# Windowed attention: two of the four evictions of the values move from ScalarE to VectorE, behind its residual addition

## The chip, the core and the metric

The kernel runs on one core of a Trainium2 chip. The metric is the device time of one execution, in microseconds (us). The core's engines run side by side, each through its own queue in order, and wait for one another by semaphores: TensorE (PE; its weight loads are shown apart as PEld), VectorE (DVE), ScalarE (ACT), GpSimd (POOL) and SyncE (SP), which issues most of the transfers. Matmuls write PSUM, which is divided into eight banks; DVE and ACT read PSUM and write SBUF, the working memory. Both memories have 128 partitions.

## The reference, cut to what matters

Four blocks are computed one after the other on an input of 16 images, 28 by 28 pixels, 32 channels: window attention, a state space block, a triangle product and a recurrence. The change lies in the first one alone:

```python
x = x + _L0_conv_ref(_gn(x), w_qkv, b_qkv, w_proj, b_proj)     # block 1, then blocks 2 to 4
...
# _L0_conv_ref, windows of 7 x 7 pixels, 4 heads of 8 channels
qkv = win @ w_qkv + b_qkv
q, k, v = (qkv[0], qkv[1], qkv[2])
attn = jnp.einsum('whnd,whmd->whnm', q, k) * scale
attn = jax.nn.softmax(attn, axis=-1)
out = jnp.einsum('whnm,whmd->whnd', attn, v)
out = out @ w_proj + b_proj
```

## The kernel before

The 128 partitions hold four images of 32 channels each, and four such groups of images follow one another in the free dimension. A group has four strips of 7 rows, so the attention runs through 16 strips (`NS`), 0 to 15. A strip holds four windows for each image. Every engine has its own function for one step s of this pipeline (`pe_att`, `act_att`, `dve_att`), and each is written so that step s works on several strips at once. PE's step s, in order:

1. `transposes(0)` of the exponentials of strip s−1, then `scores(0)` and `scores(1)` of strip s (L1143), then `transposes(1)` (L1181);
2. the queries and keys of strip s+1 (L1219, L1220), then `transposes(2)` and `transposes(3)`;
3. `project` of strip s−2 (L1163), which waits for DVE's AO;
4. the values of strip s+1 (L1235), written into bank 5 or 6 by turns;
5. `av` of strip s−1: the product of attention and values (L1194), and the sums of the softmax (L1202).

The transposes use the same banks 5 and 6, four to a step by turns. So `transposes(1)` of step s overwrites the bank that held the values for strip s, and waits until they have been evicted.

ACT's step s evicts the four groups of transposes (`turned_out`, PT, L691), adds the biases to queries and keys (Qw L708, Ks L713), takes the exponentials (Pr, L700), evicts the values into `Vst` with four activations of 64 partitions by 128 elements (L732), and turns the sums into reciprocals by a logarithm and an exponential (den, L739 and L741). The values go to `Vst[:, np_]`, the buffer that `av` of the same step reads for the strip before; their eviction therefore waits for `av_r` besides `v_r`.

DVE's step s takes the maxima of the first two groups of scores (mx, L1837), subtracts them (Ts, L1843), multiplies the attended values of strip s−2 by the reciprocals (AO, L1849), takes maxima and subtracts for the last two groups, and adds the projection to X (L1862), the residual addition. Between its steps DVE prepares the weights of later blocks and the statistics and normalization of images: `shaped` behind step 1, `tapped` behind step 2 (NB, L1781 and L1783), a normalization (XN, L1750) and `turned_weights` (TB, L1788 to L1793) behind step 3, a normalization behind step 4, `gathered` behind step 5 (W, L1797 to L1801), `spread_out` behind step 6, `block_stats` behind step 10 (stats L1731, mv L1893), `projections` behind step 11, `padded` twice behind step 12 (XP, L1905). POOL masks the keys (Km, L462) and copies the windows (xw, L457).

The order on each engine is the order in which its function is written; there is no scheduler. Steps 3 and on run partly in loops of two steps (`Fori`).

Of the kernel before, what the change touches and what calls it, by code (L numbers as in the profile page):

```python
# [9 lines left out]
ACT = mybir.ActivationFunctionType  # L10
AX = mybir.AxisListType

P = 128
# [10 lines left out]
NH, HD = 4, 8  # L24
NW = W // WS
ST = WS * W
NS = N // ST
# [12 lines left out]
def build(nc, a, out):  # L40
    ctx = ExitStack()
    with ctx:
# [3 lines left out]
        def sem(name):  # L46
            return ctx.enter_context(nc.semaphore(name))
# [144 lines left out]
        s_ae = sem("s_ae")  # L192
        s_bv = sem("s_bv")
        s_tb = sem("s_tb")
        s_dl = sem("s_dl")
        s_mv = sem("s_mv")
        s_rs = sem("s_rs")
        s_xn = sem("s_xn")
# [109 lines left out]

        def image_z(b):
            return Zc[:, H * b:H * b + H, :]  # L310

        def columns(h):
            return slice(HT * h, HT * h + HT)
# [330 lines left out]
        def _(eng):  # L644
# [34 lines left out]
            def act_att(s, par, before_output=None):  # L679
# [40 lines left out]
                if nxt:  # L720
                    eng.wait_ge(v_r, s + 2)
                    if not fixed or s >= 1:
                        eng.wait_ge(av_r, s)
                    if fixed and s < 0:
                        eng.wait_ge(s_mk2, 3)
                    vb = banks[5 + (par + 1) % 2]
                    for u in range(2):
                        for o in range(2):
                            src = vb[64 * o:64 * o + 64, 0:2 * P].rearrange("p (m e q d) -> p m e q d", m=8, e=2, q=2)[:, :, :, u, :]
                            dst = Vst[64 * u:64 * u + 64, np_, o].rearrange("p v g e n -> p (v g) (e n)")  # L730
                            dst = bass.AP(dst.tensor, dst.offset + HD * u, [list(dst.ap[0]), [64, 8], [48, 2], [1, HD]])
                            ins = eng.activation(dst, src, ACT.Copy)  # L732
                        ins.then_inc(ring_r, 1)

                if before_output:
                    before_output()
# [369 lines left out]
        def _(eng):  # L1106
# [13 lines left out]
            def pe_att(s, par, early=None, late=None):  # L1120
# [48 lines left out]
                def transposes(g):  # L1169
                    eng.wait_ge(exp_r, 4 * (s - 1) + g + 1)  # L1170

                    if g == 0:
                        eng.wait_ge(ring_r, base if last else base - 2)
                    elif g == 1:
                        eng.wait_ge(ring_r, base)
                    else:
                        eng.wait_ge(ring_r, base + g - 1)
                    bk = banks[5 + (par + 1 + g) % 2]
                    for k in range(4):
                        pg = Pr[:, np_, g, 2 * k:2 * k + 2, :].rearrange("p h k -> p (h k)")  # L1180
                        ins = eng.transpose(bk[:, P * k:P * k + P], pg, ident[:, :])  # L1181
                    ins.then_inc(t_r, 1)
# [125 lines left out]
            def delta(b, h):  # L1308
                eng.wait_ge(c_["u"], 2 * b + h + 1)
                if h == 0:  # L1310
                    claim("delta", b)
                if b == 0:
                    eng.wait_ge(sub_r, 4 * NS)
                    if h == 0:
                        eng.wait_ge(s_dl, 1)
                eng.matmul(result("delta", b)[:, h, :], BD[:, U_DL, :], US[:, b, HT * h:HT * h + HT], start=True, stop=True).then_inc(p_["delta"], 1)

            def gate(b):
# [385 lines left out]
        def _(eng):  # L1704
# [119 lines left out]
            def dve_att(s, par):  # L1824
# [6 lines left out]
                def shifted(part):  # L1831
                    if not cur:
                        return
                    groups = (2 * part, 2 * part + 1)
                    eng.wait_ge(s_r, 2 * s + part + 1)
                    for g in groups:
                        eng.tensor_reduce(mx[:, g, :], banks[g][:, 0:392].rearrange("p (m k) -> p m k", k=WT), AX.X,  # L1837
                                          ALU.max).then_inc(max_r, 1)
                    for g in groups:
                        eng.wait_ge(max_r, 4 * s + g + 1)  # L1840
                        if not fixed or s >= 1:
                            eng.wait_ge(exp_r, 4 * (s - 1) + g + 1)
                        eng.tensor_tensor(Ts[:, g, :, :], banks[g][:, 0:392].rearrange("p (m k) -> p m k", k=WT),  # L1843
                                          bcast(mx[:, g, :], 2, WT), ALU.subtract).then_inc(sub_r, 1)

                def attended():
# [2 lines left out]
                    eng.tensor_tensor(windows(AO[:, par, :]), by_window(banks[7][:, 0:ST]),  # L1849
                                      by_window(den[:, :]), ALU.mult).then_inc(ao_r, 1)  # L1850

                shifted(0)
                if prv2:
                    attended()
                shifted(1)
                if prv2:
                    eng.wait_ge(pj_r, s - 1)
                    if fixed and s == NS - 1:
                        eng.tensor_copy(W4[:, U_DL, :], banks[4][:, 400:400 + C])
                        link(eng.tensor_tensor(vec[:, V_BZF:V_BZF + 1], vec[:, V_BZ:V_BZ + 1], banks[4][:, 400 + C:401 + C], ALU.add))  # L1860
                    xs = X[:, strip(s - 2)]
                    eng.scalar_tensor_tensor(xs, banks[4][:, 0:ST], vec[:, V_BP:V_BP + 1], xs, ALU.add, ALU.add).then_inc(x1_r, 1)  # L1862

            dve_att(0, 0)
            gn_mean(gn_stats(J - 1, J), 1, J)
            eng.wait_ge(s_bv, 1)
# [46 lines left out]
            padded(1, 1)  # L1913
            for s in (13, 14, 15):
                dve_att(s, s % 2)
            spread_weights(U_DL, U_CV).then_inc(s_dl, 1)
            selections()
            dve_att(16, 0)
            block_stats(2)
# [354 lines left out]
```

## Time and profile before

| | us |
|---|---|
| median of 3 runs (450.45 to 452.41) | 450.64 |
| the profiled execution | 454.63 |
| its span | 452.9 |
| attention, within the span | about 17 to 122 |

| busy in the span | us | share |
|---|---|---|
| PE (matmul) | 364.8 | 81% |
| PEld (weight load) | 240.1 | 53% |
| DVE | 327.6 | 72% |
| ACT | 295.5 | 65% |
| POOL | 176.9 | 39% |

The profile is that of one execution. A share of busy time is a mean over stages with different limits; what a change is worth in one stage is read from the waits of that stage. In rows of the timeline, times count from the start of the span, the second number is the duration of the group, xN counts its instructions, and brackets give the idle time of the engine just ahead and what ended it. A matmul of 32-bit numbers appears as two records.

### The profile page before, as it was taken

What the parts mean: (1) busy time and instruction counts of PE and PEld (TensorE: products, weight loads), DVE (VectorE), ACT (ScalarE), POOL (GpSimd) and SP (SyncE); (2) the same over time, 40 slices, a digit from 0 to 9 for tenths busy, and PEclk for the clock granted to TensorE, in tenths of its full rate; (3) what the DMA queues carried; (4) which work ended last, traced back from release to release, by engine and by line L of the source; (5) the groups of instructions that cost most, each with busy time, mean ns of one, the idle gap of its engine ahead of it and who ended that gap; (6) DMA issues with size and microseconds to landing.
All of it is one profiled execution on the core that took longest, in us unless ns stands there. A gap on an engine that the chain in (4) does not pass through costs nothing. (4 is left out here: it accounts for less than half of the span.)

```text
span 452.9 us, 10776 instructions
## 1 busy us (share of the span) xinstructions
PE 364.8 (81%) x3985; PEld 240.1 (53%) x3985; DVE 327.6 (72%) x603; ACT 295.5 (65%) x591; POOL 176.9 (39%) x149
## 2 busy tenths in 40 slices
PE   5699999999995959967766755568988979888885
PEld 5577777777652411522232312223674559877774
DVE  1779886887813977896999899995658866544443
ACT  2389899999856895697769746419884354333332
POOL 7134223321104259649937995764261400000000
PEclk9679999999998995897998858587899989999999
DMA  6110000005050400140000000000030001111111
GB/s 155 5 20 6 1 0 1 0 0 123 3 124 0 112 12 1 22 102 0 0 0 2 0 0 0 0 0 1 1 73 1 1 2 15 22 20 20 20 20 25
DMA packets 24447, 10.34 MB, mean 23 GB/s; under 512 B 20976, under 2 KB 22768, under 8 KB 24416
## 3 DMA queue, kind: packets, MB, share of 16 engines
q1 hardware_dynamic: 23624, 9.87, 10.9%
q8 instruction: 18, 0.29, 0.3%
q10 hardware_dynamic: 792, 0.07, 0.1%
q14 instruction: 13, 0.11, 0.1%
HBM read 2.00 MB, written 1.61 MB: 8 GB/s over the span
## 5 line engine op out<-in xcount | busy, mean ns | idle before, releaser
L1355 PE MATMUL pair<-BCf,sel 96*128 96x392 bf16 x128 | 39.2, 406 | 32.6 <-DVE Hs L1948 28.6
L493 POOL TENSOR_TENSOR YA<-YA,hC 128x784 f32<-128x784 f32 x27 | 51.7, 1915 | 33.0 <-DVE hC L1964 32.1
L1948 DVE TENSOR_TENSOR_SCAN Hs<-dA,pair 128x784 f32<-128x784 f32 x32 | 57.1, 1785 | 1.2 <-ACT dA L833 0.3
L462 POOL TENSOR_TENSOR Km<-Ks,mask 128x784 f32<-128x784 f32 x16 | 24.1, 1507 | 69.5 <-ACT Ks L713 69.5
L1355 PEld LDWEIGHTS pair<-BCf,sel 96*128 96x128 bf16 x128 | 10.8, 107 | 72.0 <-issue 70.2
L1837 DVE TENSOR_REDUCE mx<-pair 128x8 f32<-128x392 f32 x64 | 32.9, 556 | 19.6 <-PE pair L1143 19.5
L1941 DVE TENSOR_TENSOR pair<-DU,pair 128x784 f32<-128x784 f32 x32 | 31.2, 974 | 12.5 <-PE pair L1355 12.1
L1181 PE MATMUL pair<-ident,Pr 128*128 128x128 f32 x256 | 38.6, 284 | 0.5 <-ACT Pr L700 0.5
L1181 PEld LDWEIGHTS pair<-ident,Pr 128*128 128x128 f32 x256 | 29.1, 144 | 11.5 <-issue 9.6
L1652 PE MATMUL pair<-hst,BD 128*128 128x112 f32 x168 | 26.4, 294 | 9.5 <-DVE hst L2237 8.5
L833 ACT ACTIVATE dA<-DL,Aneg 128x784 f32<-128x784 f32 x32 | 29.0, 940 | 6.9 <-DVE Hs L1948 6.8
L1843 DVE TENSOR_TENSOR Ts<-pair,mx 128x392 f32<-128x392 f32 x64 | 32.8, 553 | 0.0
L1091 ACT ACTIVATE gates<-pair 128x224 f32<-128x224 f32 x28 | 10.0, 357 | 34.9 <-PE pair L1652 34.9
L691 ACT ACTIVATE PT<-pair 128x392 f32<-128x392 f32 x64 | 29.8, 496 | 4.4 <-PE pair L1181 3.6
L700 ACT ACTIVATE Pr<-Ts 128x392 f32<-128x392 f32 x64 | 31.4, 548 | 1.6 <-DVE Ts L1843 0.8
L2224 DVE SCALAR_TENSOR_TENSOR prods<-gates 128x112 f32<-128x112 f32 x28 | 7.7, 275 | 32.6 <-ACT gates L1091 32.6
L1652 PEld LDWEIGHTS pair<-hst,BD 128*128 128x128 f32 x168 | 21.5, 196 | 13.9 <-DVE hst L2237 13.5
L1291 PE MATMUL pair<-SX,W 96*32 96x392 f32 x192 | 23.0, 593 | 5.5 <-ACT BCf L802 5.5
L1964 DVE TENSOR_TENSOR hC<-Hs,pair 128x784 f32<-128x784 f32 x27 | 25.6, 950 | 1.4 <-PE pair L1355 1.4
L1640 PE MATMUL pair<-XN,BD 128*128 (+1 forms) x168 | 25.1, 286 | 1.8 <-ACT XN L1071 1.8
L478 POOL TENSOR_TENSOR BCf<-BCf 64x784 f32<-64x784 f32 x8 | 11.9, 1486 | 28.0 <-ACT BCf L802 28.0
L1640 PEld LDWEIGHTS pair<-XN,BD 128*128 128x128 f32 x168 | 21.3, 194 | 2.3 <-ACT XN L1071 2.3
(260 smaller groups left out, 909.5 us busy)
## 6 DMA issues: line engine op xcount, KB each, us to landing
SX<-XP SPq DMA_DIRECT2D x48, 112.2 KB
XT<-in_x SPq DMA_DIRECT2D x4, 392.0 KB, 6.7
out<-Os SPq DMA_DIRECT2D x28, 56.0 KB, 1.8
AD<-Aa SPq DMA_DIRECT2D x4, 196.0 KB
NB<-in_L_conv_x_proj_w SPq DMA_DIRECT2D x4, 3.0 KB
DW<-in_L_conv_dw SPq DMA_DIRECT2D x4, 1.1 KB
W<-in_L_conv_w_qkv ACTq DMA_DIRECT2D x1, 48.0 KB
vec<-in_L_conv_b_qkv ACTq DMA_DIRECT2D x3, 0.5 KB
```

Source lines behind the costliest of these rows:

```text
L493: eng.tensor_tensor(y, y, hC[:, n % NHC, :], ALU.add).then_inc(g_ya, 1)
L691: eng.activation(PT[:, g].rearrange("p a b (o q) -> p (a b o) q", o=2), banks[5 + (par + 1 + g) % 2][:, :].rearrange("p (m k) -> p m k", k ...
L700: eng.activation(Pr[:, par, g, :, 0:WT], Ts[:, g, :, :], ACT.Exp).then_inc(exp_r, 1)
L833: eng.activation(dA[:, n % NA, :], DL[:, c % 2, :], ACT.Exp, scale=Aneg[:, n:n + 1]).then_inc(a_da, 1)
L1181: ins = eng.transpose(bk[:, P * k:P * k + P], pg, ident[:, :])
L1355: ins = eng.matmul(SPREAD[s][:, columns(h)], sel[:, n, :], upper(BCf[:, c % 2, s, columns(h)]), start=True, stop=True)
L1640: eng.matmul(zb[k].rearrange("p (b n) -> p b n", b=J), BD[:, U_X + k, :], xt, start=False, stop=False, skip_group_check=True)
L1652: ins = eng.matmul(zb[k], BD[:, U_M + k, :], hst[:, 1 - par, :], start=False, stop=True, skip_group_check=True)
L1837: eng.tensor_reduce(mx[:, g, :], banks[g][:, 0:392].rearrange("p (m k) -> p m k", k=WT), AX.X, ALU.max).then_inc(max_r, 1)
L1843: eng.tensor_tensor(Ts[:, g, :, :], banks[g][:, 0:392].rearrange("p (m k) -> p m k", k=WT), bcast(mx[:, g, :], 2, WT), ALU.subtract).then_ ...
L1941: eng.tensor_tensor(SPREAD[0], DU[:, c % 2, :], SPREAD[0], ALU.mult).then_inc(v_b, 1)
L1948: eng.tensor_tensor_scan(Hs[:, n % 2, :], dA[:, n % NA, :], SPREAD[0], 0.0, ALU.mult, ALU.add).then_inc(v_s, 1)
```

## The change

A new helper `values_in(eng, np_, o, bank)` issues the two evictions whose source is partitions 64·o to 64·o+63 of the bank: one into the lower half of the partitions of `Vst` (u = 0), one into the upper (u = 1). ACT calls it with o = 0 and raises `ring_r` by 2 once. DVE calls it with o = 1, as two copies, at the end of its step, behind the residual addition and ahead of what stands between the steps, and raises the new semaphore `v_e`. `transposes(1)` waits for `v_e` besides `ring_r`. DVE gets a step −1, which consists of these copies for strip 0 alone. To make room for `v_e`, the semaphore `s_dl` is dropped, and PE's first delta product in block 2 waits for `s_sel`, which DVE raises some instructions later.

```diff
+        def values_in(eng, np_, o, bank):
+
+            for u in range(2):
+                src = bank[64 * o:64 * o + 64, 0:2 * P].rearrange("p (m e q d) -> p m e q d", m=8, e=2, q=2)[:, :, :, u, :]
+                dst = Vst[64 * u:64 * u + 64, np_, o].rearrange("p v g e n -> p (v g) (e n)")
+                dst = bass.AP(dst.tensor, dst.offset + HD * u, [list(dst.ap[0]), [64, 8], [48, 2], [1, HD]])
+                ins = eng.activation(dst, src, ACT.Copy) if eng is nc.scalar else eng.tensor_copy(dst, src)
+            return ins
...
-                    vb = banks[5 + (par + 1) % 2]
-                    for u in range(2):
-                        for o in range(2):
...
-                            ins = eng.activation(dst, src, ACT.Copy)
-                        ins.then_inc(ring_r, 1)
+                    values_in(eng, np_, 0, banks[5 + (par + 1) % 2]).then_inc(ring_r, 2)
...
                     elif g == 1:
                         eng.wait_ge(ring_r, base)
+                        if not last:
+                            eng.wait_ge(v_e, s + 1)
...
-                        eng.wait_ge(s_dl, 1)
+                        eng.wait_ge(s_sel, 1)
...
+                def values():
+
+                    eng.wait_ge(v_r, s + 2)
+                    if not fixed or s >= 1:
+                        eng.wait_ge(av_r, s)
+                    values_in(eng, np_, 1, banks[5 + (par + 1) % 2]).then_inc(v_e, 1)
+
+                if fixed and s < 0:
+                    values()
+                    return
                 shifted(0)
...
                     eng.scalar_tensor_tensor(xs, banks[4][:, 0:ST], vec[:, V_BP:V_BP + 1], xs, ALU.add, ALU.add).then_inc(x1_r, 1)
+                if not fixed or s + 1 < NS:
+                    values()
+
+            eng.wait_ge(s_mk2, 3)
+            dve_att(-1, 1)
             dve_att(0, 0)
...
-            spread_weights(U_DL, U_CV).then_inc(s_dl, 1)
+            spread_weights(U_DL, U_CV)
             selections()
```

On DVE, between AO of step 2 and the maxima of step 3, before (each row is a line, an operation, output and input, its size and what it waits for):

```order
L1849 TENSOR_TENSOR AO<-pair,den 128x4x7x7 [waits rec_r]
L1837 TENSOR_REDUCE mx<-pair 128x8 [waits s_r]
L1837 TENSOR_REDUCE mx<-pair 128x8
L1843 TENSOR_TENSOR Ts<-pair,mx 128x392 [waits exp_r,max_r] x2
L1862 SCALAR_TENSOR_TENSOR X<-pair,vec,X 128x196 [waits pj_r]
L1781 TENSOR_SCALAR NB<-WIN,C 128x32 x3
L1783 TENSOR_SCALAR NB<-W8X,DW 128x32 x9
L1837 TENSOR_REDUCE mx<-pair 128x8 [waits s_r,s_v]
```

The same stretch of DVE now:

```order
L1853 TENSOR_TENSOR AO<-pair,den 128x4x7x7 [waits rec_r]
L1841 TENSOR_REDUCE mx<-pair 128x8 [waits s_r]
L1841 TENSOR_REDUCE mx<-pair 128x8
L1847 TENSOR_TENSOR Ts<-pair,mx 128x392 [waits exp_r,max_r] x2
L1876 SCALAR_TENSOR_TENSOR X<-pair,vec,X 128x196 [waits pj_r]
L318 COPY Vst<-pair 64x8x2x8 [waits av_r,v_r]
L318 COPY Vst<-pair 64x8x2x8
L1785 TENSOR_SCALAR NB<-WIN,C 128x32 x3
L1787 TENSOR_SCALAR NB<-W8X,DW 128x32 x9
L1841 TENSOR_REDUCE mx<-pair 128x8 [waits s_r,s_v]
```

Two copies stand between the residual addition and the weights that DVE prepares, and these and the next maxima come behind them.

On ACT, from the exponentials of step 1 to the first eviction of transposes of step 2, before:

```order
L700 ACTIVATE Pr<-Ts 128x8x49 [waits sub_r] x4
L732 ACTIVATE Vst<-pair 64x8x2x8 [waits av_r,v_r]
L732 ACTIVATE Vst<-pair 64x8x2x8 x3
L739 ACTIVATE den<-pair 128x196 [waits sum_r]
L741 ACTIVATE den<-den 128x196 [waits ln_r]
L691 ACTIVATE PT<-pair 128x392 [waits sum_r,t_r]
```

The same stretch of ACT now:

```order
L709 ACTIVATE Pr<-Ts 128x8x49 [waits sub_r] x4
L318 ACTIVATE Vst<-pair 64x8x2x8 [waits av_r,v_r]
L318 ACTIVATE Vst<-pair 64x8x2x8
L741 ACTIVATE den<-pair 128x196 [waits sum_r]
L743 ACTIVATE den<-den 128x196 [waits ln_r]
L700 ACTIVATE PT<-pair 128x392 [waits sum_r,t_r]
```

Two of the four evictions are gone; the order of the others is as it was.

On PE, around `transposes(1)` of step 1, now:

```order
L1145 MATMUL pair<-Km,Qw 64x196 [waits sub_r]
L1145 MATMUL pair<-Km,Qw 64x196 x7
L1185 MATMUL pair<-ident,Pr 128x128 [waits v_e,ring_r,exp_r]
L1185 MATMUL pair<-ident,Pr 128x128 x3
L1223 MATMUL pair<-XN,BD 128x196 [waits k_r]
```

The order is that of before; the first transpose waits for `v_e` besides `ring_r` and `exp_r`.

## Rows read from the trace of the kernel before

**Rows 1.** Busy time by stage, one strip: time, PE, PEld, DVE, ACT, POOL, clock, transfers.

```profile
72.58:78.98 6.40, 6.13 (x139) 4.90 (x140) 4.47 (x11) 5.99 (x17) 1.81 (x2) 1.00 0.01 1
```

**Rows 2.** Timeline of that loop: start, duration, engine, line, operation, names, count.

```profile
75.93 0.91 PE L1194 MATMUL pair<-PT,Vst 128*32 128x49 f32 x64
...
76.64 0.41 DVE L1862 SCALAR_TENSOR_TENSOR X<-pair,vec,X 128x196 f32 x1
...
77.20 1.11 ACT L732 ACTIVATE Vst<-pair 64x128 f32<-64x128 f32 x4
...
78.89 0.66 PE L1181 MATMUL pair<-ident,Pr 128*128 128x128 f32 x4
78.98 1.04 DVE L1837 TENSOR_REDUCE mx<-pair 128x8 f32<-128x392 f32 x2 [1.93 <-PE pair L1143]
...
80.88 0.35 DVE L1849 TENSOR_TENSOR AO<-pair,den 128x196 f32<-128x196 f32 x1
...
81.36 0.59 PE L1163 MATMUL pair<-AO,BD 128*128 128x196 f32 x2 [0.27 <-DVE AO L1849]
```

**Rows 3.** List of waits, 30 to 122 us: us in total, times, longest.

```profile
DVE mx L1837 <- PE pair L1143: 17.2, 11, 2.1
...
PE pair L1163 <- DVE AO L1849: 3.6, 12, 0.4
...
ACT Qw L708 <- PE pair L1220: 2.7, 12, 0.3
```

**Rows 4.** Timeline around the maxima of strips 3, 4 and 11.

```profile
37.60 0.41 DVE L1862 SCALAR_TENSOR_TENSOR X<-pair,vec,X 128x196 f32<-128x196 f32 x1
37.92 0.76 DVE L1781 TENSOR_SCALAR NB<-WIN,C 128x32 f32<-128x32 f32 x3
...
40.01 1.04 DVE L1837 TENSOR_REDUCE mx<-pair 128x8 f32<-128x392 f32 x2
...
46.48 1.04 DVE L1837 TENSOR_REDUCE mx<-pair 128x8 f32<-128x392 f32 x2
...
48.38 0.35 DVE L1849 TENSOR_TENSOR AO<-pair,den 128x196 f32<-128x196 f32 x1
...
49.18 0.60 PE L1163 MATMUL pair<-AO,BD 128*128 128x196 f32 x2
...
91.76 0.28 DVE L1893 BATCH_NORM_AGGREGATE mv<-stats 128x2 f32<-128x12 f32 x2
...
91.96 0.98 DVE L1837 TENSOR_REDUCE mx<-pair 128x8 f32<-128x392 f32 x2
```

**Rows 5.** Timeline: the maxima of strips 2, 6 and 13.

```profile
33.53 1.04 DVE L1837 TENSOR_REDUCE mx<-pair 128x8 f32<-128x392 f32 x2 [2.08 <-PE pair L1143]
...
59.66 1.04 DVE L1837 TENSOR_REDUCE mx<-pair 128x8 f32<-128x392 f32 x2 [0.74 <-PE pair L1143]
...
104.71 1.04 DVE L1837 TENSOR_REDUCE mx<-pair 128x8 f32<-128x392 f32 x2 [0.73 <-PE pair L1143]
```

**Rows 6.** Groups by line and shape: busy us, mean ns; last row from the timeline.

```profile
L262 DVE COPY X<-pair 128x336 f32<-128x336 f32 x2 | 1.5, 756 | 0.0
...
L1849 DVE TENSOR_TENSOR AO<-pair,den 128x196 f32<-128x196 f32 x15 | 5.2, 350 | 0.0
...
L1859 DVE COPY W<-pair 128x32 f32<-128x32 f32 x1 | 0.2, 174 | 0.0
...
L732 ACT ACTIVATE Vst<-pair 64x128 f32<-64x128 f32 x64 | 17.1, 267 | 0.8
...
L1818 DVE CAST sel<-ident 32x1024 bf16<-32x1024 f32 x3 | 2.0, 680 | 0.0
...
122.40 2.07 DVE L1818 CAST sel<-ident 32x1024 bf16<-32x1024 f32 x3
```

**Rows 7.** Timeline: the end of the selections and the first delta product.

```profile
124.62 0.17 DVE L1822 TENSOR_SCALAR Aneg<-AE 128x8 f32<-128x8 f32 x1
...
132.17 1.77 PE L1316 MATMUL pair<-US,BD 128*128 128x392 f32 x4
```

More of the change, by code:

```diff
@@ L194, in build @@
         s_tb = sem("s_tb")
-        s_dl = sem("s_dl")
+        v_e = sem("v_e")
         s_mv = sem("s_mv")
@@ L725, in act_att @@
                         eng.wait_ge(s_mk2, 3)
-                    vb = banks[5 + (par + 1) % 2]
-                    for u in range(2):
-                        for o in range(2):
-                            src = vb[64 * o:64 * o + 64, 0:2 * P].rearrange("p (m e q d) -> p m e q d", m=8, e=2, q=2)[:, :, :, u, :]
-                            dst = Vst[64 * u:64 * u + 64, np_, o].rearrange("p v g e n -> p (v g) (e n)")
-                            dst = bass.AP(dst.tensor, dst.offset + HD * u, [list(dst.ap[0]), [64, 8], [48, 2], [1, HD]])
-                            ins = eng.activation(dst, src, ACT.Copy)
-                        ins.then_inc(ring_r, 1)
+                    values_in(eng, np_, 0, banks[5 + (par + 1) % 2]).then_inc(ring_r, 2)
                 if before_output:
```

## Prediction

> **What bounds the kernel now.** I read the table by stages first, because the change touches only the attention, the stretch from about 17 to 122 us. In a strip without extra work all three engines look loaded: in 6.40 us PE is busy 6.13, ACT 5.99, DVE 4.47 [rows 1]. A share of that size doesn't say who ends last, so I took the timeline of one such strip and followed it around once [rows 2]. DVE's two maxima start at 78.98, after 1.93 us of idleness that PE's scores ended. Maxima, subtractions and the product AO follow without a gap; AO ends at 80.88 + 0.35 = 81.23. PE's projection starts at 81.36, after 0.27 us of waiting for AO. From there PE goes on without a pause through values, attention product, sums, transposes and the next scores, which release the next maxima. So the loop is PE, DVE, PE, and closes in 6.40 us.
>
> ACT isn't in it. The list of waits shows what is: DVE's maxima wait for PE's scores 11 times, 17.2 us in all; PE's projection waits for AO 12 times, 3.6 us in all; and ACT itself waits for PE, at Qw, 12 times for 2.7 us [rows 3]. ACT's evictions of the values run from 77.20 to 78.31 and nobody waits for their end: the transposes that need their bank start at 78.89, right behind the scores [rows 2].
>
> **The change part by part.** *Removed from ACT:* two of four evictions in each of 16 strips, 267 ns each [rows 6], some 0.53 us in a strip. ACT's logarithm and exponential of the sums and its first eviction of transposes come that much earlier, then ACT waits longer at Qw, which PE releases. Worth nothing on the loop.
>
> *Added to DVE:* two copies, 64 partitions by 128 elements, from PSUM. The trace has no such row. Nearest are a copy of 32 elements from PSUM, 174 ns, and AO, 196 elements with one operand in PSUM, 350 ns [rows 6]. On the line through these two, 128 elements take 174 + 96 × 1.07 = 277 ns, and I take 0.28. That the copies fill half the partitions doesn't make them shorter in this estimate: ACT's own evictions have the same half. The least is the 174 ns of the small copy. The most is the slope of the strided image copies, 336 elements in 756 ns: if all of that goes with the elements, 0.29; if only 1.07 ns an element does, 756 − 208 × 1.07 = 533 ns, and I keep 0.5 as the upper end [rows 6].
>
> What they cost in DVE's queue depends on overlap. Ordinarily neighbours overlap: the residual addition ends at 37.60 + 0.41 = 38.01, and the next operation starts at 37.92, 0.09 earlier [rows 4]. But the three copies into sel, which begin at partitions 0, 32 and 64, take 3 × 0.680 = 2.04 us of their own and 2.07 us together: none overlaps [rows 6]. The new copies begin at partition 64 in PSUM and write partitions 0 and then 64, behind and ahead of operations that begin at 0, so they are of that kind. What stands behind them then moves by the lost overlap 0.09, two times 0.28, and three starts of 0.01: **0.68 us**. With full overlap it would be 2 × (0.28 − 0.09) = 0.38.
>
> The Trainium skill, "VectorE: DVE Perf Modes", section "Two Vector instructions with no wait between them", says the same as a rule: an instruction whose input or output begins in another group of 32 partitions than the previous one in that memory starts only when all earlier ones have finished. By that rule the sum is the forecast, without it the second rival; the sel rows agree with it.
>
> *Where the copies wait.* Ahead of them stand waits for the values' matmul and the attention product of the same strip. Those matmuls end at 75.93 + 0.91 = 76.84, the residual addition at 77.05 [rows 2], so DVE doesn't stand there, and no work queued behind is blocked. The copies would end near 77.63; PE's new wait, at the transposes of 78.89, has over 1.2 us to spare. A strip without extra work thus hides all of it: 0.68 of 1.93 us. Loop registers for the new waits fall into the same idleness.
>
> *Strips with extra DVE work behind the copies.* Here the copies push that work, and the next maxima with it.
> - Strip 3 (weights prepared behind strip 2): the maxima at 40.01 follow DVE's own work, with no idle time [rows 4]. All 0.68 goes into the loop.
> - Strip 4 (normalization and transposed weights): the maxima at 46.48 have no idle time either, but PE was late too: AO ends at 48.38 + 0.35 = 48.73 and the projection starts only at 49.18, against 0.13 after AO in rows 2. So 49.18 − 48.86 = 0.32 is hidden, and 0.36 is left.
> - Strip 11 (statistics of half of the images): the maxima at 91.96 even overlap the statistics that end at 91.76 + 0.28 = 92.04 [rows 4]. They read PSUM from partition 0 after copies from 64, so they lose that 0.08 as well: 0.76.
> - Strips 6 and 13: 0.74 and 0.73 us of idleness [rows 5] just cover 0.68. Every other strip with extra work has more.
>
> *The first strips.* The copies for strip 1 delay DVE's statistics, and with them ACT's normalization, by at most 0.68 us. Strip 2's maxima have 2.08 us of idleness [rows 5], which takes this and that strip's own copies, 1.36 together. Nothing.
>
> *The swapped semaphore.* PE's first delta product now waits for the selections, ended at 124.62 + 0.17 = 124.79, instead of for the weights before them. It starts at 132.17 [rows 7]: 7.4 us of cover. Nothing.
>
> Sum: 0.68 + 0.36 + 0.76 = **1.8 us longer**. The loop has no slack in later strips that would give it back, and the stages behind the attention begin when it ends. The profiled execution took 454.63 us with a span of 452.9; it would become 456.4, its span 454.7. It lies 4.0 above the median of the runs, 450.64, so I add the difference to the median: **452.4 us**, 0.4% longer. A measurement of this kernel can tell about 0.5%, 2.25 us, from no change.
>
> **The rivals.** *ACT was the bound after all.* For it: ACT is busy 5.99 of 6.40 us [rows 1]. Against it: nobody on the loop waits for it, and it waits for PE. If its earlier evictions could bring the projection forward, the prize is PE's wait alone, 0.27 us in each of some 13 strips, 3.5 us: 447.1.
>
> *The copies overlap like other neighbours.* Then they cost 0.38: 0.38 in strip 3, 0.06 in strip 4, 0.38 in strip 11, together 0.8: 451.5. For it: most neighbours on DVE do. Against it: the sel rows, whose start partitions change as those of the new copies do.
>
> *The copies are dear and the thin covers break (the other side, slower by a measurable amount).* At 0.5 us each, if writing runs of eight elements or reading PSUM beside ACT and PE slows them, they push the work behind by 0.09 + 1.00 + 0.03 = 1.12. Strip 3 pays 1.12, strip 4 0.80, strip 11 1.20, strip 6 0.38, strip 13 0.39: 3.9 us, 454.5. It decides from where the sum passes 2.25, at a push of about 0.80, or 0.34 us a copy. For it: the image copies into strided X are slow on DVE [rows 6]. Against it: ACT writes this same strided tile in 267 ns.
>
> *The change doesn't take effect as it reads.* If PE's new wait came last, the transposes would start later in every strip; it would need copies that end 1.2 us later than worked out. I give it no time of its own.
>
> **How the numbers follow.** Forecast (held copies of about 0.28) 0.58, overlap 0.22, dear copies 0.12, ACT the bound 0.08. The forecast lies 0.45 us below the bound of slower, less than runs differ among themselves, so a third of its chance falls beyond. Slower: 0.58 × 0.3 + 0.12 = 0.29. Faster: 0.08, the ACT case. Same: 0.63. The range leaves out the ACT case and the far ends: the low end is the least price, copies of 0.174 us with overlap, 2 × (0.174 − 0.09) = 0.17 in strips 3 and 11 and nothing in strip 4, so 451.0, and 0.6 of scatter between runs below that, 450.4; the high end is the dear case with its 454.5 and the same scatter, 455.1.
>
> **What would show it.** Right: DVE's maxima of strips 3, 4 and 11 without idle time and periods longer by 0.7, 0.4 and 0.8 us; bare strips still 6.40 us with DVE idle about 1.25 before the maxima; ACT idle longer before Qw; the two copies not overlapping, 0.56 us from start to end. Wrong: bare strips shorter than 6.40 (ACT mattered), copies of 0.34 or more, idle time gone ahead of the maxima of strips 6 and 13, or PE waiting for DVE's copies at the transposes.

## The result and the profile after

The changed kernel takes 452.72 us, the median of 20 runs (450.83 to 456.51), beside 451.80 for the kernel before (20 runs, 448.75 to 454.75). The comparison by rounds gives a ratio of 1.0055 (1.0034 to 1.0076): slower by 2.5 us, with an interval from 1.5 to 3.4. The means of the 20 runs lie 1.6 us apart, the medians 0.9. The forecast of +1.8 us has the right sign and is somewhat short; its time of 452.4 is 0.3 below the median.

The profiled execution took 454.64 us with a span of 452.9, within a few hundredths what the profiled execution of before took. That is a coincidence, and the first thing to see through. ACT's first instruction behind the attention starts at 123.01 before and at 124.65 after, 1.64 us later; at 232.12, still in block 2, both profiles start the same instruction of ACT. So block 2 gave back 1.64 us in this execution. Two windows of the same 8 us of the span, in which the changed kernel runs some 2.4 us behind, show how it could; the columns are time, length, busy us of PE, PEld, DVE, ACT and POOL, granted clock, transfers. Before:

```profile
168.00:176.00 8.00, 7.54 (x38) 1.23 (x38) 4.36 (x5) 7.51 (x10) 7.07 (x5) 0.52 0.00 1
```

After:

```profile
168.00:176.00 8.00, 5.18 (x28) 0.85 (x28) 5.69 (x8) 7.94 (x11) 7.91 (x5) 0.72 0.00 1
```

PE's granted clock was 0.52 there in the one and 0.72 in the other. The same eight records of matmuls took 1.53 us before and 0.98 after:

```profile
168.46 1.53 PE L1291 MATMUL pair<-SX,W 96*32 96x392 f32 x8 [3.68 <-ACT BCf L802]
```

```profile
170.82 0.98 PE L1295 MATMUL pair<-SX,W 96*32 96x392 f32 x8 [3.68 <-ACT BCf L804]
```

That the clock alone gave the 1.64 us back is how I read it, and no run shows it. The semaphore that was swapped cost nothing in the profile: PE's first delta product starts at 133.80 instead of 132.17, as late as everything around it, and DVE's selections end at 126.43.

So the spans of two single executions say nothing about a change of 2 us; the strips have to be compared. The unit for that is the period from one strip's first maxima to the next strip's, read off the timeline of DVE. From the maxima of strip 2 to those of strip 15 it was 84.00 us before and is 85.92 now: **+1.92**, against 1.80 forecast. (The attention as a whole ended only 1.64 later in this execution: strip 0's maxima came 0.55 later, and from them to strip 2's it took 0.83 less; the part on the first strips says why.)

| period of strip | 3 | 4 | 5 | 6 | 7 | 8, 9, 10 | 11 | 12 | 13 | 14, 15 |
|---|---|---|---|---|---|---|---|---|---|---|
| before | 6.48 | 6.47 | 6.78 | 6.40 | 6.52 | 6.40 | 6.58 | 6.35 | 6.40 | 6.41 |
| after | 7.02 | 7.22 | 6.40 | 6.44 | 6.52 | 6.40 | 7.45 | 6.40 | 6.46 | 6.40 |
| difference | 0.54 | 0.75 | −0.38 | 0.04 | 0 | 0 | 0.87 | 0.05 | 0.06 | 0 |
| forecast | 0.68 | 0.36 (4 and 5) | | 0 | 0 | 0 | 0.76 | 0 | 0 | 0 |

A strip without extra work, to be laid beside [rows 1, 2]:

```profile
73.25:79.65 6.40, 6.13 (x139) 4.91 (x140) 5.06 (x12) 5.43 (x14) 1.81 (x2) 1.00 0.00 0
```

The period is the same to the hundredth. ACT went from 5.99 to 5.43 us busy and DVE from 4.47 to 5.06, and neither moved the end. The timeline of that strip after says why (start, duration, engine, line, operation, names, count, and in brackets the idle time ahead and what ended it):

```profile
73.25 1.04 DVE L1841 TENSOR_REDUCE mx<-pair 128x8 f32<-128x392 f32 x2 [1.30 <-PE pair L1145]
...
73.86 0.50 ACT L700 ACTIVATE PT<-pair 128x392 f32<-128x392 f32 x1 [0.65 <-PE pair L1185]
...
77.32 0.41 DVE L1876 SCALAR_TENSOR_TENSOR X<-pair,vec,X 128x196 f32 x1
77.76 0.60 DVE L318 COPY Vst<-pair 64x128 f32<-64x128 f32 x2
...
79.65 0.57 DVE L1841 TENSOR_REDUCE mx<-pair 128x8 f32<-128x392 f32 x1 [1.29 <-PE pair L1145]
```

DVE still waits for PE's scores, 1.30 us instead of 1.93: the copies take up 0.63 of its idleness and leave the rest. The copies start 0.03 after the residual addition's end (77.32 + 0.41 = 77.73) and take 0.60 as a pair. ACT has its half microsecond as well, and spends it waiting for PE's transposes. The list of waits from 30 to 122 us gives the totals (us in all, times, longest), to be laid beside [rows 3]:

```profile
ACT PT L700 <- PE pair L1185: 8.4, 14, 0.7
DVE mx L1841 <- PE pair L1145: 7.8, 8, 1.3
...
PE pair L1165 <- DVE AO L1853: 6.0, 12, 1.3
```

ACT's wait at PT was 1.4 us in all before. DVE's wait for the scores fell from 17.2 us to 7.8, and PE's wait for AO rose from 3.6 to 6.0. This last row, of the three the only one about an engine that waits for nobody else in a strip without extra work, grew by 2.4 us, about what the kernel lost.

### The profile page after: what moved, and what is told of

Read it like the earlier page. It is cut to its first block and busy times, and to the rows that moved or that the text cites. A ratio compares the mean times of both kernels' runs of the same rounds, so it can differ in the third digit from the quotient of the medians.

```text
span 452.9 us, 10807 instructions
## 1 busy us (share of the span) xinstructions
PE 361.6 (80%) x3985; PEld 238.2 (53%) x3985; DVE 338.1 (75%) x635; ACT 287.0 (63%) x559; POOL 176.8 (39%) x149
```

## The experiments

Theory: the two copies are held (each starts only when the operation before it has ended), cost 0.6 us in DVE's queue, and the loop pays where DVE has no idle time to hide them: strips 3, 4 and 11. Rivals: relieving ACT is worth something which the copies eat up; the copies cost their time by their partitions' order, so overlap would cure it; the copies cost something everywhere, through the new wait or through PSUM.

### ACT's relief without DVE's copies

```diff
                         eng.wait_ge(ring_r, base)
-                        if not last:
-                            eng.wait_ge(v_e, s + 1)
...
-                if not fixed or s + 1 < NS:
-                    values()
...
-            dve_att(-1, 1)
```

> The relief of ACT alone: ACT evicts its half of the values, DVE nothing, and PE's new wait is gone; so half of the values stay zero. If ACT isn't on the loop (the forecast), the strips stay at 6.40 us with DVE idle 1.93 us ahead of the maxima as before, ACT waits longer at its evictions and at Qw, and the ratio to the kernel before is 1.000, within 0.002. If ACT was the bound after all (first rival), PE's wait of 0.27 us for AO shrinks, strips get shorter and the ratio is 0.992 to 0.996.

This kernel leaves out DVE's copies and PE's wait for them, and keeps the swapped semaphore. Measured: 0.9995 (0.9959 to 1.0031). This interval and the change's, 1.0034 to 1.0076, don't meet: what the change lost came with DVE's copies or the wait for them. Strips 2 to 15 took 83.70 us, 0.30 less than before, and all of that in strip 5 (6.48 instead of 6.78; the part on strip 4 below says why that is hardly the relief). A strip without extra work took 6.40. The waits from 30 to 122 us:

```profile
DVE mx L1839 <- PE pair L1145: 16.9, 11, 2.1
ACT PT L700 <- PE pair L1183: 9.5, 15, 1.0
...
PE pair L1165 <- DVE AO L1851: 3.6, 12, 0.4
```

PE waits for AO for 3.6 us in 12 places, exactly as before. What ACT gained stands in its own wait for PE, which grew from 1.4 to 9.5 us. In this order of the work, relief for ACT is worth nothing from strip 2 on, so the change had nothing to win there; the interval alone would leave room for 1.9 us. Only strip 1 got shorter, 6.41 instead of 6.65 us, of which 0.13 was left by strip 2's maxima (see the first strips, below).

### The copies twice

Two more copies of the same shape go ahead of the real ones, into a tile that nobody reads.

```diff
-                    values_in(eng, np_, 1, banks[5 + (par + 1) % 2]).then_inc(v_e, 1)
+                    bank = banks[5 + (par + 1) % 2]
+                    for u in range(2):
+                        src = bank[64:128, 0:2 * P].rearrange("p (m e q d) -> p m e q d", m=8, e=2, q=2)[:, :, :, u, :]
+                        eng.tensor_copy(spare[64 * u:64 * u + 64, par, 0:8, :, 0:HD], src)
+                    values_in(eng, np_, 1, bank).then_inc(v_e, 1)
```

> DVE's two copies doubled: it first copies the same half of the bank to a spare tile that nobody reads, then to its place. Push of the work behind: 0.09 + 4 x 0.294 + 5 x 0.01 = 1.3 us instead of 0.65. If only missing cover costs (the forecast), bare strips stay at 6.40 us with DVE idle 0.7 us, strips 3, 4, 11 pay 0.6 more each, 6 and 13, whose cover is used up, 0.6 each, 7 about 0.4, the first strips perhaps 0.5: 3.5 to 4 us more than the change, ratio near 1.014. If the price is one for each strip (contention in PSUM, PE's wait for the copies), bare strips get longer too and the ratio is twice that of the change, about 1.011, spread over all strips.

Measured: 1.0139 (1.009 to 1.0188), of six runs. A strip without extra work still takes 6.40, with 0.68 us of idleness left ahead of the maxima instead of 1.30. Strips 1, 2, 3, 4, 6, 11 and 13 take 0.61 to 0.62 us more each than after the change: the price of a pair, 2 × 294 ns and the starts, falls due in full where the cover is gone. Strips 5 and 7, which had a little cover left, take 0.07 and 0.46 more, and strips 8, 9, 10, 14 and 15 nothing. So the copies don't cost by their mere presence, nor through the wait at the transposes.

Strip 12 doesn't fit: it took 7.93 us, 1.53 more. PE's timeline there:

```profile
98.87 0.59 PE L1166 MATMUL pair<-AO,BD 128*128 128x196 f32 x2 [1.94 <-DVE AO L1854]
...
99.88 1.53 PE L1199 MATMUL pair<-PT,Vst 128*32 128x49 f32 x64
```

and the window behind it:

```profile
99.80:103.20 3.40, 3.40 (x84) 2.44 (x84) 2.73 (x11) 1.93 (x6) 0.00 (x0) 0.51 0.00 0
```

After 1.94 us of waiting, PE soon worked at a granted clock of 0.51, its lower level of 1.2 GHz, for these 3.4 us; the product of attention and values took 1.53 us instead of 0.91 [rows 2]. Here the wait cost twice. That need not be so in every execution: the same profile has a wait of 1.57 us at strip 3's projection, and the granted clock behind it was 1.00. In the changed kernel's profile no strip came to this.

### The strips without cover back on ACT

```diff
+                    if fixed and s in (0, 2, 3, 10):
+                        values_in(eng, np_, 1, banks[5 + (par + 1) % 2]).then_inc(v_e, 1)
...
-                if not fixed or s + 1 < NS:
+                if not fixed or (s + 1 < NS and s not in (0, 2, 3, 10)):
                     values()
```

(ACT does all four evictions in steps 0, 2, 3 and 10; some loops are written out for it.)

> The change, but ACT evicts both halves in steps 0, 2, 3 and 10, behind which DVE has its long work; in all other steps DVE keeps its two copies. The loops of ACT and DVE are partly written out for that. If the loss sits in the strips without cover (forecast), strips 3, 4 and 11 return to 6.48, 6.47 and 6.58 us, strip 6 and 13 stay within 0.06 of before, and the ratio to before is 1.000, within 0.002. If it comes from something that every strip has, or from the longer program, the ratio stays near 1.005.

Measured: 1.0017 (0.9984 to 1.0051). Strips 3, 4, 5 and 11 take 6.47, 6.47, 6.48 and 6.58, and strips 2 to 15 83.76, as with the relief alone (83.70). Twelve of sixteen strips keep DVE's copies, and they cost nothing that can be seen beyond 0.03 and 0.06 us in strips 6 and 13, as after the change. What the strips lose sits in the three that the prediction named. The interval of the ratio holds both 1 and nearly the change's own 1.0055; it is the strips that decide here.

### The halves exchanged

DVE takes the lower half of the bank, into the upper partitions first, ACT the upper half: the second copy now begins at partition 0 in both memories, like the work behind it.

```diff
-            for u in range(2):
+            for u in ((1, 0) if eng is nc.vector else (0, 1)):
...
-                    values_in(eng, np_, 0, banks[5 + (par + 1) % 2]).then_inc(ring_r, 2)
+                    values_in(eng, np_, 1, banks[5 + (par + 1) % 2]).then_inc(ring_r, 2)
...
-                    values_in(eng, np_, 1, banks[5 + (par + 1) % 2]).then_inc(v_e, 1)
+                    values_in(eng, np_, 0, banks[5 + (par + 1) % 2]).then_inc(v_e, 1)
```

> The halves exchanged: DVE copies from partitions 0 to 63 of the bank, first to the upper half of the tile, then to the lower, and ACT takes 64 to 127. If an operation is held whenever its input or output begins at other partitions than the one before (forecast), the first copy still starts only when the residual addition has ended, the second when the first has ended, but the work behind starts 0.08 before the second's end: push 0.58 instead of 0.68, strips 3, 4, 11 shorter by 0.1 each than with the change, ratio 1.003 to 1.005. If only a change of the input's partitions holds, all overlap, push 0.42, ratio about 1.002 to 1.003. If holding has nothing to do with partitions, the copies take 0.60 us together as in the change.

DVE's timeline ahead of strip 3's maxima in this kernel:

```profile
36.60 0.41 DVE L1876 SCALAR_TENSOR_TENSOR X<-pair,vec,X 128x196 f32<-128x196 f32 x1
37.05 0.58 DVE L318 COPY Vst<-pair 64x128 f32<-64x128 f32 x2
37.55 0.63 DVE L1785 TENSOR_SCALAR NB<-WIN,C 128x32 f32<-128x32 f32 x3
```

The weights start at 37.55, 0.08 before the copies end at 37.63; in the changed kernel they start behind the end. The two copies still don't overlap each other: 284 ns each, 0.58 together. So the start partitions decide, and the overlap comes back where they match. In strip 11 it comes back a second time: the maxima, which read PSUM from partition 0, start 0.08 before the statistics' end at 92.44, as they did before the change [rows 4].

```profile
92.16 0.28 DVE L1911 BATCH_NORM_AGGREGATE mv<-stats 128x2 f32<-128x12 f32 x2
92.36 0.98 DVE L1841 TENSOR_REDUCE mx<-pair 128x8 f32<-128x392 f32 x2
```

Strips 3, 4 and 11 took 6.98, 7.09 and 7.20, shorter than after the change by 0.03, 0.14 and 0.26 where I had expected 0.1 each, and strips 2 to 15 85.35, 0.57 less. (Strip 3 gains so little because the three weights behind the copies take 0.63 us here and 0.53 after the change.) The ratio, 1.0004 (0.9968 to 1.0041), can't be told from 1, nor clearly from the 1.0055 of the change.

### The order of DVE's work instead of its amount

The profile after pointed at PE's wait for AO. This edit of the kernel *before* moves AO between the maxima and the subtractions, so that it ends some 1 us earlier:

```diff
-                def shifted(part):
+                def shifted(part, between=None):
...
                                           ALU.max).then_inc(max_r, 1)
+                    if between:
+                        between()
                     for g in groups:
...
-                shifted(0)
-                if prv2:
+                shifted(0, attended if prv2 else None)
+                if prv2 and not cur:
                     attended()
```

> The kernel before with one thing moved: DVE's product AO stands between the first maxima and their subtractions, instead of behind the subtractions. If the loop is PE, DVE, PE over maxima, subtractions, AO and projection (the reading that the forecast rests on), AO ends 1 us earlier, PE's wait of 0.27 us for it goes, and the projection is then limited by the keys on ACT, 0.13 after 81.07, so 0.16 of each bare strip is won: strips of 6.24 us, 2 us in all, ratio 0.995 to 0.996. If the loop is closed by PE alone or by ACT's queue, strips stay at 6.40 us and the ratio at 1.000.

Measured: 0.9934 (0.9904 to 0.9963), 448.79 us. This beats both kernels. A strip without extra work:

```profile
70.46 1.04 DVE L1837 TENSOR_REDUCE mx<-pair 128x8 f32<-128x392 f32 x2 [1.75 <-PE pair L1143]
...
71.41 0.35 DVE L1851 TENSOR_TENSOR AO<-pair,den 128x196 f32<-128x196 f32 x1
...
71.53 1.04 PE L1181 MATMUL pair<-ident,Pr 128*128 128x128 f32 x8
...
72.61 0.60 PE L1163 MATMUL pair<-AO,BD 128*128 128x196 f32 x2
```

AO ends at 71.76, while PE still transposes; the projection starts with no idle time of PE, and the period fell from 6.40 to 6.23. Of the bracket of [rows 2] at the projection, 0.27 us, this won 0.17 in a strip without extra work, as expected, and it was an instruction's place in DVE's queue that held it, not ACT's evictions of the values.

### AO early in the changed kernel, and with the strips without cover on ACT

The same edit of the changed kernel:

> The same move in the changed kernel. Bare strips 6.24 us as in the run before this one, but strips 3, 4 and 11 are bound by DVE's own queue, which gets no shorter by the move: they stay near 7.0, 7.2 and 7.4 us. Sum against the kernel before: 1.9 lost, 0.4 lost in the first strips, 2 won, ratio 0.999 to 1.001. If the relief of ACT were worth something once AO is out of the way, this run would beat the one before it; the forecast's reading says it loses to it by the price of the change, 0.005.

Measured: 0.9937 (0.9911 to 0.9963). I had expected the change to keep its cost, and it hardly did. Strips 3, 4 and 11 still take 7.02, 7.23 and 7.46, but the strips behind them are short: 5.85, 5.51, 5.85 and 5.71 for strips 5, 8, 12 and 14. With AO early PE can catch up behind a long strip, as I read it, and strips 2 to 15 take 82.49, 0.58 more than in the edit of before (81.91) instead of 1.92.

Two kernels join early AO to the strips without cover on ACT, one with AO ahead of the maxima (`attended()` before `shifted(0)`), one with AO between as above:

> AO ahead of the maxima, which the relief of ACT makes possible because the reciprocals are ready about 0.5 us earlier, with both halves of the values on ACT in steps 0, 2, 3 and 10. If AO's place is all that matters, bare strips 6.24 us as with AO in the middle, ratio 0.995 to 0.997. If the relief helps the chain of queries and keys on ACT, which would now be last, bare strips fall below 6.2 us and this run beats the one with AO in the middle of the kernel before.

> AO between the maxima and the subtractions, and both halves of the values on ACT in steps 0, 2, 3 and 10, so the moved AO together with the part of the change that DVE can hide. If PE alone is left as the bound, its projections follow one another every 6.23 us or less in all strips but strip 4, 80.9 us from strip 2 to strip 15 as with AO first (84.2 before), and the ratio is 0.990 to 0.993. If the part of the change that is kept is worth nothing, it equals AO in the middle of the kernel before: 81.9 us and 0.993 to 0.995.

Measured: 0.9941 (0.9906 to 0.9975) and 0.9953 (0.9916 to 0.999). Strips 2 to 15 took 80.53 and 80.66, the least of all and 1.3 us below the edit of before, of which some 0.5 is a pause of PE in that kernel's profile (at strip 4, below). Most of another 0.46 is ACT's relief. In the edit of before, ACT works on the statistics of half of the images ahead of step 12 (lnv, rstd), and PE's transposes wait for ACT's eviction of earlier ones:

```profile
96.80 1.09 PE L1181 MATMUL pair<-ident,Pr 128*128 128x128 f32 x8 [0.24 <-ACT PT L691]
```

With AO between and two evictions fewer on ACT they don't wait:

```profile
94.90 1.04 PE L1189 MATMUL pair<-ident,Pr 128*128 128x128 f32 x8
```

The projection behind them follows the one before it after 6.61 us in the first and 6.15 in the second. So once AO is out of the way, part of ACT's relief reaches the loop, in these profiles. The times of these four kernels don't show it, though I had expected them to: they can't be told apart, and the simplest of them, AO moved in the kernel before, is as good as any. Early AO with ACT's relief and without DVE's copies wasn't run.

### The first strips

Step 0's copies alone go back to ACT (`s not in (0,)` in place of the four steps above). The first run is one execution, the second is the same kernel, timed:

> The change, but in step 0 ACT evicts both halves, so that DVE's statistics of the last images and ACT's normalization aren't pushed. If the copies of step 0 cost 0.4 us in the first strips (what the trace after suggests), strip 1 takes 6.65 us or less instead of 7.17, and the time from strip 2 to strip 15 stays at 85.9 us as with the change. If the first strips are indifferent to it (the prediction), strip 1 stays at about 7.1 us at the same clock.

> The change with both halves on ACT in step 0 once more, timed, since TensorE's granted clock in the first strips was 0.73 in the look before, against 0.85 with the change. At a clock of 0.8 or more: strips 1 and 2 together 11.9 us if the copies of step 0 held them up (the changed kernels took 12.32 three times at 0.85 to 0.93), 12.3 if not. Ratio to before 1.004 to 1.005 in the first case, 1.005 to 1.006 in the second; the two can hardly be told apart by the ratio.

Measured: 1.0034 (1.0003 to 1.0065); the one execution took 453.4 us. Strip 1 went from 7.17 back to 6.66 and 6.67, but strip 2 from 5.15 to 5.95 and 6.26. From strip 0's maxima to strip 2's it took 12.61 and 12.93 us, more than the 12.32 after the change. The windows of that stretch show what else differed, after the change:

```profile
20.93:33.25 12.32, 10.63 (x183) 8.39 (x183) 11.62 (x31) 8.39 (x23) 3.62 (x4) 0.85 0.18 19
```

the second of these runs:

```profile
19.95:32.88 12.93, 11.94 (x182) 9.53 (x182) 10.80 (x30) 9.79 (x27) 3.62 (x4) 0.71 0.19 17
```

and the kernel with AO between and the strips without cover on ACT:

```profile
19.66:31.62 11.96, 9.99 (x182) 7.92 (x182) 10.80 (x30) 9.13 (x26) 3.62 (x4) 0.88 0.20 18
```

At a granted clock of 0.71, PE is busy 11.94 of 12.93 us and sets the pace. At 0.85 to 0.88 it isn't, and DVE's busy time comes to the front: 12.32 us with DVE's copies behind step 0, 11.96 without. More profiles fall in with each side: the halves exchanged and early AO in the changed kernel (copies on DVE) 12.32 at 0.91 and 0.93, and the strips without cover on ACT 11.94 at 0.84. With the copies twice it is 13.55 at 0.94, 1.23 more for two further pairs. Only AO ahead of the maxima doesn't fit (12.67 at 0.93, with step 0 on ACT), and its trace says why: there strip 2's maxima stand behind AO, which waits for ACT's reciprocals.

```profile
32.83 0.36 DVE L1857 TENSOR_TENSOR AO<-pair,den 128x196 f32<-128x196 f32 x1 [0.61 <-ACT den L745]
33.11 1.03 DVE L1845 TENSOR_REDUCE mx<-pair 128x8 f32<-128x392 f32 x2
```

So step 0's copies cost about 0.37 us when PE runs at the high clock there. Strip 1 by itself doesn't hang on the clock: it took 6.65 to 6.67 us in the seven profiles in which ACT evicts all the values of step 0, though the clock in it lay between 0.50 and 0.87, and 7.02 to 7.17 in the three with one pair on DVE. What the clock decides is strip 2: it took 5.15 to 5.29 us where PE ran at 0.71 or more in strip 1, and 5.84 to 6.62 where it ran at 0.50 or 0.51 (the copies twice and AO ahead of the maxima left out). Both runs of this section had 0.50 there, so that they show strip 1's part of the cost and not what is left of it; the 0.37 comes from a comparison across kernels that differ elsewhere too.

## Why the prediction was right, and where its steps were off

**The loop was read rightly.** PE, DVE, PE closes in 6.40 us, and ACT isn't in it. The 6.40 that stayed and the run with the relief alone show both; the first rival, 447.1, falls. It had the size of the prize about right, since the early AO collected some 3 us, but the wrong cause: not ACT's evictions but AO's place kept the projection waiting. "Worth nothing on the loop" has one exception, strip 1, to which the first strips below come back.

**The copies' price was right.** Forecast 0.28 each and 0.56 together, no overlap; measured 294 ns each, 0.60 together:

```profile
L318 DVE COPY Vst<-pair 64x128 f32<-64x128 f32 x32 | 9.4, 294 | 0.7
...
L318 ACT ACTIVATE Vst<-pair 64x128 f32<-64x128 f32 x32 | 8.3, 260 | 0.2
```

The line through a copy of 32 elements and AO's 196 came 6% short, and the starts are longer than 0.01: the work behind the copies moves by 0.74 to 0.76 us in strips 3, 4 and 11, not 0.68. The dear copies (0.5) and the overlapping ones fall; the run with the halves exchanged shows that the start partitions do it, as the sel rows had suggested.

**Strip 3 was mis-sized: 0.54 instead of 0.68.** The step that failed is "All 0.68 goes into the loop". The push itself was 0.76: the three weights start 1.08 behind the start of the residual addition instead of 0.32. DVE had no idle time there, yet 0.21 of it was hidden. In [rows 4] three preparations of weights take 0.76 us; their group in the profile before, with the least, median and greatest duration in ns behind it, and POOL's timeline at the same moment:

```profile
L1781 DVE TENSOR_SCALAR NB<-WIN,C 128x32 f32<-128x32 f32 x3 | 0.8, 594 | 0.0
...
L1781 DVE TENSOR_SCALAR NB<-WIN,C x3: 471/595/716, 37.9 to 38.2; 128x32 f32<-128x32 f32 x3
```

```profile
37.00 1.60 POOL L466 MEMSET XP<- 128x1800 f32 x1
```

After, the same on DVE and on POOL:

```profile
37.31 0.41 DVE L1876 SCALAR_TENSOR_TENSOR X<-pair,vec,X 128x196 f32<-128x196 f32 x1
37.76 0.60 DVE L318 COPY Vst<-pair 64x128 f32<-64x128 f32 x2
38.39 0.53 DVE L1785 TENSOR_SCALAR NB<-WIN,C 128x32 f32<-128x32 f32 x3
38.83 1.40 DVE L1787 TENSOR_SCALAR NB<-W8X,DW 128x32 f32<-128x32 f32 x9
40.27 1.04 DVE L1841 TENSOR_REDUCE mx<-pair 128x8 f32<-128x392 f32 x2
```

```profile
36.66 1.60 POOL L475 MEMSET XP<- 128x1800 f32 x1
```

Before, the three began from 37.92 on, in the middle of a memset that ran to 38.60, and took 716, 595 and 471 ns; the later each began, the shorter it was, and the first ended at 38.64, just behind the memset. After, the copies carry them past the memset's end at 38.26; they start at 38.39 and take 236 ns each. The nine behind them take 1.40 us instead of 1.62. Strip 3's maxima begin 2.41 us behind the start of the residual addition before [rows 4] and 2.96 after, and the 0.55 between is what the strip lost. A busy DVE row without idle time can still hold a wait, inside the instruction. In the run with the strips without cover on ACT the three stand beside the memset again and take 0.75 us.

The Trainium skill, "SBUF — State Buffer", section "Who interferes with whom", says that VectorE in its two-port modes and GpSimd share a pair of ports, which the first to come holds for its whole instruction. The rows agree with it, if the three run in such a mode, which no row says; and the copies, which read PSUM, were not slowed beside the same memset (292 and 295 ns against a mean of 294).

**Strip 4: 0.37 for strips 4 and 5 together, 0.36 forecast, on a cover that not every profile has.** The push is 0.74 instead of 0.68 and the cover 0.37 instead of 0.32, so the two errors cancel. The step rests on PE being late there by 0.32 [rows 4]. The trace of before has the reason, which the prediction didn't have: PE's last weight loads for strip 4's scores stood for 0.47 us, waiting for nothing that the profile shows.

```profile
46.45 0.20 PEld L1143 LDWEIGHTS pair<-Km,Qw 32*64 32x64 f32 x7 [0.47 <-issue]
```

The same loads in the kernel with the relief alone:

```profile
46.32 0.20 PEld L1145 LDWEIGHTS pair<-Km,Qw 32*64 32x64 f32 x7 [0.18 <-issue]
```

0.29 us apart, which is about strip 5's 6.78 against 6.48. Of the twelve profiles three have such a pause there (before, the copies twice, early AO in the kernel before: 0.45 to 0.66 us), the others at most 0.20 in the scores' loads. What makes it stays open, and so does whose it is: both profiles of kernels without the change have it, which speaks for the kernel before, and so has one with the change, which speaks for chance. PE has no wait there that ACT's relief could shorten. If the pause is there in every execution of before, strips 2 to 15 lost 1.92; if not, strips 4 and 5 paid the whole push, 0.66, and the figure is the one against the relief alone, 85.92 − 83.70 = **2.2**.

**Strip 11 was a little short: 0.87 instead of 0.76.** The overlap of maxima and statistics is gone, as forecast:

```profile
93.20 0.28 DVE L1911 BATCH_NORM_AGGREGATE mv<-stats 128x2 f32<-128x12 f32 x2
93.51 1.04 DVE L1841 TENSOR_REDUCE mx<-pair 128x8 f32<-128x392 f32 x2
```

93.51 against 93.48: with the 0.08 of before this makes 0.11. The push adds 0.74: the statistics start 1.07 behind the start of the residual addition, and before it was 0.33. The statistics themselves take 0.02 more. Together that is the 0.87. Before:

```profile
89.44 0.41 DVE L1862 SCALAR_TENSOR_TENSOR X<-pair,vec,X 128x196 f32 x1
89.77 1.96 DVE L1731 BATCH_NORM_STATS2 stats<-X 128x6 f32<-128x392 f32 x4
```

After:

```profile
90.12 0.41 DVE L1876 SCALAR_TENSOR_TENSOR X<-pair,vec,X 128x196 f32 x1
91.19 1.97 DVE L1735 BATCH_NORM_STATS2 stats<-X 128x6 f32<-128x392 f32 x4
```

**Strips 6 and 13 are covered almost to the end:** ahead of their maxima no idle time is left, and with strip 12 they lost 0.15 together. The forecast had nothing for these. Strip 3 came out 0.14 below the forecast, strip 11 0.11 and these three 0.15 above it, so that 1.92 lies so near 1.80 is in part luck.

**The first strips were the step that failed in kind.** "Nothing" rested on 2.08 us of idleness ahead of strip 2's maxima [rows 5]. That idleness was measured at a granted clock of 0.69, with PE late; after the change, at 0.85, strip 2's maxima have none. There DVE's work is on the path, and step 0's copies push ACT behind DVE's statistics and PE behind ACT. In the kernel before, ACT's normalization followed its own evictions without a pause, and with the relief alone it waited for DVE's statistics:

```profile
25.86 0.30 ACT L664 ACTIVATE lnv<-mv,epsc 128x3 f32<-128x3 f32 x1
```

```profile
25.88 0.30 ACT L673 ACTIVATE lnv<-mv,epsc 128x3 f32<-128x3 f32 x1 [0.36 <-DVE mv L1746]
```

So in step 0 ACT was on the path after all, and relieving it took strip 1 from 6.65 to 6.41; the copies then brought it to 7.17, 0.76 more, which is the push of strip 3 again. ACT's timeline after:

```profile
26.93 0.30 ACT L673 ACTIVATE lnv<-mv,epsc 128x3 f32<-128x3 f32 x1 [1.12 <-DVE mv L1748]
```

and PE's:

```profile
27.99 1.06 PE L1185 MATMUL pair<-ident,Pr 128*128 128x128 f32 x8 [0.72 <-ACT PT L700]
```

Strip 1 lost 0.51 net, and strip 2 gives 0.14 of it back, so that 0.37 us is left where the clock is high there. No pair of executions shows these 0.37 directly: in the profiled pair the first strips got 0.83 shorter, because PE was late in the execution before. With them the sum is 1.92 + 0.37 = 2.3, or 2.2 + 0.37 = 2.6; the comparison gives 2.5 (1.5 to 3.4).

**ACT's idle time** grew before PT, from 1.4 to 8.4 us, and not before Qw as written (2.7 us both times): ACT comes to its first transposes earlier than PE does.

**The chances.** The measured ratio lies just beyond the half per cent, on the side that had 0.29; 0.63 stood on no measurable change. The interval reaches to both sides of that bound. The forecast of 1.8 is short by the first strips, 0.37, and perhaps by the cover of strip 4, 0.30; both covers came from PE being late in the one execution that was profiled. Without them it would have stood at 2.2 or 2.5, at the bound itself.

## What to carry to other kernels

An engine that is busy 94% of a loop may still be waiting at every turn; moving work off it pays only if somebody on the loop waits for it, and here the row to act on was the consumer's own bracket, PE's 0.27 us of waiting for AO, which a change of order in one queue removed. Who is waited for can differ from strip to strip: the relief of ACT was worth nothing in the bare strips and 0.24 us in strip 1. Work that is moved to another engine costs exactly where that engine has no idle time, so the price is counted strip by strip, against each strip's own cover. A cover that comes from PE being late, through a low granted clock or a pause without a releaser, may belong to the execution that was profiled: ask what is left of it when PE is on time.

## What the runs showed of the hardware

- Two copies of 64 partitions by 128 elements from PSUM on DVE, with start partitions that change from one to the next, take 294 ns each and don't overlap (0.60 for the pair). When the second one's partitions match those of the work behind it, that work starts 0.08 us before the copies' end.
- Three small DVE operations in SBUF (32 elements each) took 716, 595 and 471 ns beside a memset of POOL, the first of them ending 0.04 us behind it, and 236 ns each when issued after it.
- PE's weight loads paused for 0.45 to 0.66 us at one place in three of twelve profiles, with no releaser.
- PE's granted clock was 0.51 for 3.4 us soon behind a wait of 1.94 us, and the product of attention and values took 1.53 us instead of 0.91; behind a wait of 1.57 us in the same profile it was 1.00.
- In the same 8 us of the span, in block 2, the granted clock was 0.52 in one profile and 0.72 in another, the same matmuls taking 1.53 and 0.98 us, and it lay between 0.69 and 0.94 over the first strips of the profiles here. The runs of the kernel before alone spread over 6 us (448.75 to 454.75), more than twice what the change costs.
